# Macaron transformer block: the halves of both layer norms are split before the turn, and DMA transposes turn them in place of TensorE

**Profiler page.** The page is one execution under the profiler, slowest core; times in us unless marked ns, Lnnn a source line. Parts: engine busy times, 40 slices in busy tenths (PEclk is TensorE's granted clock), DMA queues, the critical chain, the costliest instruction groups (busy, mean ns, idle before and its releaser), DMA issues.

```text
span 1253.7 us, 29349 instructions
## 1 busy us (share of the span) xinstructions
PE 1095.7 (87%) x9161; PEld 842.5 (67%) x9161; DVE 1022.8 (82%) x2400; ACT 885.7 (71%) x2155; POOL 924.6 (74%) x1046
## 2 busy tenths in 40 slices
PE   4888999778898888888889888888888888899998
PEld 2554555667787777777777777777777777555555
DVE  5987886788999999999999999999999998533333
ACT  4554565787887878878788787787877887454443
POOL 5643545688888888888888888888888888344443
PEclk9999999999999999999999999999999999999999
DMA  9200000033233322333233323333233323100000
GB/s 326 85 1 1 0 0 1 14 63 63 55 64 63 62 57 57 63 63 57 57 62 63 63 52 61 63 63 58 54 63 63 62 54 64 35 17 33 17 33 33
DMA packets 214034, 67.82 MB, mean 54 GB/s; under 512 B 201200, under 2 KB 212720, under 8 KB 213744
## 3 DMA queue, kind: packets, MB, share of 16 engines
q1 hardware_dynamic: 213568, 67.13, 25.2%
q10 hardware_dynamic: 432, 0.27, 0.1%
HBM read 12.85 MB, written 4.19 MB: 14 GB/s over the span
## 4 chain that ended last, share of the span: by engine, by line
POOL 38%; issue 23%; DVE 11%; PE 6%; ACT 3%; POOLq 1%; DMA 0%; DVEq 0%; ACTq 0%; SPq 0%
POOL SCR L362 13%; POOL SCR L347 11%; POOL SCR L343 9%; POOL SCR L330 5%; PE bank L619 5%; DVE SCR L955 5%; DVE bank L974 3%; ACT SCR L474 1%; DVE ARENA L985 1%; POOL VE L352 1%; DVE NM L974 1%; DVE ARENA L994 1%; ACT SCR L502 1%; PE bank L590 0%; PE bank L580 0%
## 5 line engine op out<-in xcount | busy, mean ns | idle before, releaser
L362 POOL TENSOR_SCALAR SCR<-SCR,RI 128x128 f32<-128x128 f32 (+1 forms) x512 | 278.4, 544 | 42.6 <-DVE RI L990 2.5
L330 POOL TENSOR_TENSOR SCR<-SCR 128x512 f16<-128x512 f32 x128 | 151.3, 1183 | 197.3 <-ACT SCR L425 197.2
L343 POOL TENSOR_TENSOR SCR<-SCR 128x512 f32<-128x512 f32 x160 | 215.0, 1344 | 53.7 <-DVE SCR L955 51.8
L502 ACT ACTIVATE SCR<-bank,NM 128x128 f32<-128x128 f32 (+1 forms) x512 | 208.5, 419 | 47.4 <-DVE NM L974 45.4
L619 PE MATMUL bank<-SCR 128*128 128x128 f16 (+1 forms) x1536 | 158.3, 254 | 87.8 <-POOL SCR L347 82.1
L347 POOL TENSOR_TENSOR SCR<-SCR 128x512 f16<-128x512 f32 x160 | 222.3, 1398 | 10.8 <-ACT SCR L528 0.7
L994 DVE TENSOR_TENSOR ARENA<-SCR,ARENA 128x768 f16<-128x768 f32 x128 | 195.7, 1529 | 10.2 <-ACT ARENA L509 10.2
L825 DVE SCALAR_TENSOR_TENSOR SCR<-SCR,CS,bank 128x512 f32<-128x512 f32 x128 | 95.2, 743 | 127.0 <-PE bank L590 90.2
L619 PE MATMUL bank<-WOH,ARENA 128*128 128x256 f16 x1024 | 194.1, 278 | 2.8 <-DVE X L1017 1.6
L619 PEld LDWEIGHTS bank<-SCR 128*128 128x128 f16 x1536 | 116.0, 100 | 116.4 <-issue 81.3
L474 ACT COPY SCR<-bank 64x512 f32<-64x512 f32 x320 | 185.6, 580 | 6.7 <-PE bank L619 0.8
(11 more groups left out here) (126 smaller groups left out, 2150.3 us busy)
## 6 DMA issues: line engine op xcount, KB each, us to landing
out<-X SPq DMA_DIRECT2D x7, 512.0 KB, 2.9
X<-in_x SPq DMA_DIRECT2D x1, 2560.0 KB, 9.9
ARENA<-in_wq SPq DMA_DIRECT2D x1, 2048.0 KB, 12.9
ARENA<-in_wo SPq DMA_DIRECT2D x1, 2048.0 KB, 18.1
SCR<-ARENA SPq DMA_TRANSPOSE x128, 3.6
X<-in_x SPq DMA_DIRECT2D x3, 512.0 KB, 9.7
X<-in_wu SPq DMA_DIRECT2D x1, 1024.0 KB, 6.9
X<-in_wg SPq DMA_DIRECT2D x1, 1024.0 KB, 8.8
```

The costliest lines, as they stand in the source:

```text
L330: gp.tensor_tensor(HL[:, f % 4, :], H32[:, f % 2, :], HH[:, f % 4, :], ALU.subtract).then_inc(s["hl_done"], 1)
L343: gp.tensor_tensor(QK[:, m, :], M1[:, m, :], M2[:, m, :], ALU.add).then_inc(add, 1)
L362: last = gp.tensor_scalar(EX[:, par, lo:hi], EX[:, par, lo:hi], RI[:, par, c:c + 1], PS, ALU.mult, ALU.mult)
L502: last = act.activation(EX[:, par, 384 * hh + lo:384 * hh + hi], SBK[hh][:, lo:hi], ACT.Exp, bias=NM[:, par, c:c + 1], scale=-1.0, accum_o ...
```

**Old kernel.**

- time, median of 3 runs: 1266.81 us (1255.55, 1267.07, 1266.81)
- profiled execution: time / span: 1255.5 us / 1253.7 us
- busy share of PE, DVE, ACT, POOL: 87%, 82%, 71%, 74%
- granted TensorE clock, mean: 0.973
- PE, DVE, ACT, POOL busy of 50.00 us at 110:160 (first feed-forward layer): 46.59, 42.33, 29.33, 24.52
- PE, DVE, ACT, POOL busy of 200.00 us at 600:800 (attention): 176.28, 186.83, 162.81, 175.34
- PE, DVE, ACT, POOL busy of 80.00 us at 1100:1180 (last feed-forward layer): 79.46, 29.05, 39.84, 35.48

**Task.**

```python
def _layernorm(x, axis=-1, eps=1e-05):
    m = jnp.mean(x, axis=axis, keepdims=True)
    v = jnp.var(x, axis=axis, keepdims=True)
    return (x - m) / jnp.sqrt(v + eps)

# ffn: up = x @ tern(W_up).T ; gate = x @ tern(W_gate).T ; (silu(up) * gate) @ tern(W_down).T
# attention: q, k, v = x @ Wq, x @ Wk, x @ Wv ; rotary(q, k) ; softmax(q @ k.T * scale, causal) @ v
#            * head_scale ; @ Wo
x = x + 0.5 * _L0_ffn_ref(_layernorm(x), W_up, W_gate, W_down)
x = x + _L0_attn_ref(_layernorm(x), Wq, Wk, Wv, Wo, head_scale)
x = x + 0.5 * _L0_ffn_ref(_layernorm(x), W_up, W_gate, W_down)
```

**Change tried.** The normed rows are split where `center` wrote them, with the rows still on the partitions: ACT casts a whole tile of 1024 f32 a partition (512 for a batch in the attention) to the high half in a new buffer `NHL` (`NHL2`), and DVE subtracts it for the low half. One DMA transpose on SyncE's queue, 16 blocks of 128x128 f16 a tile and 8 a batch, then puts both halves turned into `XX`, which takes the place of `XH` and `XL` in another layout. The PE transposes, their PSUM banks and the waits for them go, but for the first tile, which is made as before. The last cross-partition maximum of the attention weights is turned on PE at the end of tile 2 (after its last `up`), and PE no longer waits for the scales made of it before it goes on to tile 3.

```diff
-        XH = sb("XH", [P, DC, TOK], F16)
-        XL = sb("XL", [P, DC, TOK], F16)
+        XX = sb("XX", [P, BATCH * 2 * DC * SEQ], F16)
+        XXB = XX[:, :].rearrange("p (b m) -> p b m", b=BATCH)
+        NHL = sb("NHL", [P, 2, 2, 512], F16)
+        NHL2 = sb("NHL2", [P, 2, 512], F16)
...
-        XN7 = ARENA[:, 4096:5120].rearrange("p (b n) -> p b n", b=4)
+        XN7 = ARENA[:, 4096:5120].rearrange("p (t c s d) -> p t c s d", t=2, c=DC, s=2)
...
-        XN = pieces(6144, 7168, F32, 4)
+        XN = SCR[:, 6144:7168].rearrange("p (t c s d) -> p t c s d", t=2, c=DC, s=2)
...
-        XN2 = pieces(8704, 9216, F32, 2)
+        XN2 = SCR[:, 8704:9216].rearrange("p (c s d) -> p c s d", c=DC, s=2)
...
+        def x_tile(n, part, c):
+
+            return XXB[:, bass.ds(2 * n, 2), part * 512 + c * SEQ:part * 512 + (c + 1) * SEQ]
+
+        def x_rows(b, part, c, lo=0, size=SEQ):
+
+            return XX[:, bass.ds(b * 1024 + (part * 512 + c * SEQ + lo), size)]
...
+            def turn_norm(q, tile, turned):
+
+                if isinstance(q, int):
+                    sp.wait_ge(ln_lo, q)
+                else:
+                    ready = sp.to_reg(q)
+                    sp.wait_ge(consts, 5)
+                    sp.wait_ge(ln_lo, ready)
+                sp.dma_start_transpose(XX[:, bass.ds(tile * 2048, 2048)].rearrange("p (k n) -> p k n", n=P),
+                                       NHL[:, :, :, :].rearrange("p t m n -> p (t m n)")).then_inc(ln_x[turned], 16)
+
+            def turn_rows(e):
+
+                if isinstance(e, int):
+                    sp.wait_ge(a_lo, e + 1)
+                else:
+                    ready = sp.to_reg(e + 1)
+                    sp.wait_ge(consts, 5)
+                    sp.wait_ge(a_lo, ready)
+                sp.dma_start_transpose(XX[:, bass.ds(e * 1024, 1024)].rearrange("p (k n) -> p k n", n=P),
+                                       NHL2[:, :, :].rearrange("p m n -> p (m n)")).then_inc(a_x, 16)
+
+            turn_norm(1, 1, 1)
             sp.wait_ge(tern[0], 4)
             sp.wait_ge(tern[1], 4)
             sp.dma_start(XV[:, 12:32, :], xv[:, 12:32, :]).then_inc(xin[3], 16)
+            with sp.Fori(1, TILES - 1) as n:
+                turn_norm(2 * n, n + 1, 0)
+                turn_norm(2 * n + 1, n - 1, 1)
+            turn_norm(2 * TILES - 2, TILES - 2, 0)
 
             def turn_probs(par):
                 sp.dma_start_transpose(PT[:, par, :, :], PR[:, par, :]).then_inc(pt_t[par], 16)
 
-            for e in range(2):
-                sp.wait_ge(p_lo, e + 1)
-                turn_probs(e)
-            with sp.Fori(1, STEPS // 2) as m:
-                for par in range(2):
-                    ready, used = sp.to_reg(2 * m + par + 1), sp.to_reg(2 * m + par - 1)
-                    sp.wait_ge(consts, 5)
-                    sp.wait_ge(p_lo, ready)
-                    sp.wait_ge(o_done, used)
-                    turn_probs(par)
+            def batch(b):
+                for i in range(PAIRS):
+                    if real(b, i, 3):
+                        e, par = PAIRS * b + i - 3, (i - 3) % 2
+                        if isinstance(e, int):
+                            sp.wait_ge(p_lo, e + 1)
+                            wait(sp, o_done, e - 1)
+                        else:
+                            ready, used = sp.to_reg(e + 1), sp.to_reg(e - 1)
+                            sp.wait_ge(consts, 5)
+                            sp.wait_ge(p_lo, ready)
+                            sp.wait_ge(o_done, used)
+                        turn_probs(par)
+                    if isinstance(b, int) and (b, i) == (0, 3):
+                        turn_norm(2 * TILES - 1, TILES - 1, 1)
+                    if i == 2 and ends(b) is not None:
+                        turn_rows(ends(b))
+
+            batches(sp, batch)
+            turn_rows(BATCH - 1)
...
-            def ln_hi(q, tile, banks=TB):
+            def first_hi():
                 for c in range(DC):
-                    act.wait_ge(ln_t, 2 * q + c + 1)
-                    act.copy(XH[:, c, bass.ds(tile * TILE, TILE)], banks[c][:, :]).then_inc(ln_xh, 1)
+                    act.wait_ge(ln_t0, c + 1)
+                    act.copy(x_tile(0, 0, c), TB[c][:, :].rearrange("p (t n) -> p t n", t=2)).then_inc(ln_xh0, 1)
+
+            def norm_hi(q, turned, times, rows=XN):
+
+                act.wait_ge(ln_xn, 4 * q + 4)
+                wait(act, ln_x[turned], 16 * times)
+                act.copy(NHL[:, :, 0, :], rows.rearrange("p t c s d -> p t (c s d)")).then_inc(ln_hi, 1)
...
+            def rows_hi(e):
+
+                act.wait_ge(a_xn, 2 * e + 2)
+                wait(act, a_x, 16 * e)
+                act.copy(NHL2[:, 0, :], XN2.rearrange("p c s d -> p (c s d)")).then_inc(a_hi, 1)
...
-            def turn(q, rows=XN, banks=TB):
-
-                wait(pe, ln_xl, 2 * q)
+            def first_turn():
+
                 for s in range(SUB):
-                    pe.wait_ge(ln_xn, 4 * q + s + 1)
+                    pe.wait_ge(ln_xn, s + 1)
                 for c in range(DC):
                     for s in range(SUB):
-                        last = pe.transpose(banks[c][:, s * P:(s + 1) * P], rows[:, s, c * P:(c + 1) * P], IDF[:, :])
-                    last.then_inc(ln_t, 1)
+                        last = pe.transpose(TB[c][:, s * P:(s + 1) * P], XN[:, s // 2, c, s % 2, :], IDF[:, :])
+                    last.then_inc(ln_t0, 1)
...
-                pe.wait_ge(ln_xl, 12)
                 pe.transpose(TB[0][:, 0:P], PM4[:, :], IDF[:, :]).then_inc(a_turn, 1)
+
+            def largest_everywhere():
+
                 pe.wait_ge(a_diag, 2)
                 pe.matmul(AMAX, ONES[:, :], AMD[:, :], start=True, stop=True).then_inc(a_tot, 1)
...
+                    if layer == 0 and isinstance(n, int) and (n, f) == (2, 7):
+                        largest()
...
-            largest()
-            pe.wait_ge(a_sc, 1)
+                if n == 1:
+                    pe.wait_ge(ln_x[1], 16)
+                else:
+                    pe.wait_ge(ln_x[0], 16 * (n - 1))
+                ffn(0, n, True)
+            largest_everywhere()
             with pe.Fori(CUT0, TILES - 1) as n:
-                pe.wait_ge(ln_xl, 4 * n - 2)
-                ffn(0, n, ln_jobs(n), True)
-            pe.wait_ge(ln_xl, 4 * TILES - 6)
-            ffn(0, TILES - 1, ln_jobs(TILES - 1), True)
+                pe.wait_ge(ln_x[0], 16 * n - 16)
+                ffn(0, n, True)
+            pe.wait_ge(ln_x[0], 16 * (TILES - 2))
+            ffn(0, TILES - 1, True)
...
-            def turn_rows(e, j):
-
-                if isinstance(e, int) or j:
-
-                    wait(pe, a_xl, 2 * e + j)
-                pe.wait_ge(a_xn, 2 * e + j + 1)
-                for c in range(DC):
-                    last = pe.transpose(RB[:, c * P:(c + 1) * P], XN2[:, j, c * P:(c + 1) * P], IDF[:, :])
-                last.then_inc(row_t, 1)
...
-                        if ends(b) is not None:
-                            pe.wait_ge(a_xl, 2 * ends(b) + 1 + g)
-                        elif isinstance(b, int) and b == 0:
-                            pe.wait_ge(ln_xl, 4 * TILES - 2)
+                        if isinstance(b, int) and b == 0:
+                            pe.wait_ge(ln_x[0], 16 * (TILES - 1))
                         project_v(RB, b, g)
...
+            pe.wait_ge(a_x, 16 * (BATCH - 1))
+            ffn(1, 0, False)
             with pe.Fori(1, TILES) as n:
-                ffn(1, n, [], True)
+                pe.wait_ge(a_x, 16 * BATCH)
+                ffn(1, n, True)
...
             def center(q, tile, rows=XN):
                 ve.wait_ge(ln_rs, q + 1)
-                wait(ve, ln_t, 2 * q)
+                if isinstance(q, int) and q == 1:
+                    ve.wait_ge(ln_t0, DC)
+                else:
+                    wait(ve, ln_lo, q - 1)
                 for s in range(SUB):
-                    ve.tensor_scalar(rows[:, s, :], X[:, bass.ds(tile * (SUB * D) + s * D, D)], MV[:, s, 0:1],
-                                     RSTD[:, s:s + 1], ALU.subtract, ALU.mult).then_inc(ln_xn, 1)
-
-            def ln_lo(q, tile, banks=TB):
+                    ve.tensor_scalar(rows[:, s // 2, :, s % 2, :], X[:, bass.ds(tile * (SUB * D) + s * D, D)].rearrange("p (c d) -> p c d", c=DC),
+                                     MV[:, s, 0:1], RSTD[:, s:s + 1], ALU.subtract, ALU.mult).then_inc(ln_xn, 1)
+
+            def first_lo():
                 for c in range(DC):
-                    cols = bass.ds(tile * TILE, TILE)
-                    ve.wait_ge(ln_xh, 2 * q + c + 1)
-                    ve.tensor_tensor(XL[:, c, cols], banks[c][:, :], XH[:, c, cols], ALU.subtract).then_inc(ln_xl, 1)
+                    ve.wait_ge(ln_xh0, c + 1)
+                    ve.tensor_tensor(x_tile(0, 1, c), TB[c][:, :].rearrange("p (t n) -> p t n", t=2), x_tile(0, 0, c),
+                                     ALU.subtract).then_inc(ln_xl0, 1)
+
```

(107 more changed lines are left out.)

14 lines of the change are left out of this document (5 added, 9 removed).

**Predicted.** The prediction took PE to bound the first and last layers, and a ring of DVE, POOL and ACT the attention. Its terms, 12 + 2 - 1.5 + 1, made about 13 us off: 1252 us, range 1237 to 1267.

**After the run.** The kernel now needs 0.89% more time.

The changed kernel took 1276.78 us (median of 4 executions, 1276.63 to 1277.62) against 1266.88 us (4 executions) of the kernel before: ratio 1.0089, 95% interval 1.0061 to 1.0117. Taken again later, both kernels on one chip, it was 1266.52 us against 1255.62 us: ratio 1.0084, 1.0066 to 1.0102. Either way it is 10 to 11 us slower.

What follows compares the result with a forecast made beforehand.

Steps and rivals of the forecast that it cites:

- 12 us gained in the first layer: First feed-forward layer: about 2 us saved in each of some six tiles, 12 us in all.
- 1.5 lost in the attention: Attention: 0 to 3 us lost, entered in the sum as 1.5, with DVE 0.2 us more a batch.
- The 1 to 2 us forecast for the earlier turn of the attention weights' maximum: First layer: the maximum's earlier turn and the dropped wait for the scales give 1 to 2 us more.
- the ring of engines that paces the attention: Attention: bound by a ring of DVE, POOL and ACT, DVE busiest at 186.83 of 200 us.
- two subtractions of 0.41 us traded for one of about 1.0: Attention, DVE: this trade adds 0.2 us a batch, 3 us in all.
- POOL slowed by SBUF work: Attention: wider DVE work slows POOL, 0.15 us a step, 19 us over 128, about 1273 us; slower by over 1%: 0.08.
- The 1.51 us: Attention: time of DVE's 768-element instruction, from which 1024-element subtractions from SBUF were put at about 2.0 us each.
- the DMA transposes have most of a tile to land: First layer: DMA transposes have most of a tile to land; in the attention, most of a batch.
- its 14 turns and their waits: First layer: 14 turns off PE and 12 us of waits, about 26 us if PE stayed the bound.
- 22.5: First layer: a tile expected to take 22.3 to 22.8 us, against 24.4 before.
- the 2.0 us each that were forecast: First layer: two DVE subtractions of 1024 elements from SBUF, about 2.0 us each, replacing four of 0.68.
- 22.0 were forecast: First layer: DVE's busy time goes from about 20.7 to 22.0 us a tile.

**Why the prediction was wrong.**

**The direction.** The forecast was 1252 us (its terms add up to 13.5 us gained on 1266.8, so to 1253), with 12 us gained in the first layer and 1.5 lost in the attention. Measured were 10 us on top (1.0089 times the kernel before, and 1.0084 when both were timed again). Executions of either kernel fall on two levels 10 to 11 us apart; in traces of the same level the first layer and its passage into the attention lost 2.2 us (6.2 lost in its first tile, 4.0 regained behind it), 14 batches of the attention lost 8.55, and the rest gained 1.0. The 1 to 2 us forecast for the earlier turn of the attention weights' maximum did not show: PE's waits around it were 3.2 us before (1.3, 0.6 and 1.3) and 3.3 after (0.8 and 2.5).

**The main cause: DVE's subtraction for the low half came to read both its inputs from SBUF, and held up POOL's multiplications beside it.** Before, DVE subtracted out of PSUM in two pieces of 0.41 us and POOL's four multiplications of that step took 2.51 us. After, one subtraction of 0.68 us out of SBUF made them 3.04. POOL is in the ring of engines that paces the attention (45% of the chain that ended last in the changed kernel's profile is POOL's), so a batch went from 52.49 to 53.10 us. With DVE's subtraction kept in its place and at its 0.68 us but fed from PSUM, POOL was back at 2.50 us, batches at 52.53 where the level was that of the 52.49 (53.28 against 53.80 on the other), and the excess over the kernel before fell from 10.9 us (1266.5 against 1255.6) to 3.3 (1259.4 against 1256.1). With the attention's whole part undone it was 3.7 us (1259.7 against 1256.1): nothing else of that part costs anything that can be measured. With the DMA transposes of the attention's rows left out instead, POOL's multiplications still took 3.03 us and batches 53.8, as in the changed kernel on the same level.

The Trainium skill, "SBUF — State Buffer", section "Who interferes with whom", says that a DVE instruction with two SBUF inputs contends with a GpSimd instruction that reads SBUF, because its second input comes through the read interface that they share; one with at most one SBUF input, outside the 2-port modes, does not. The runs agree: POOL's four multiplications took 3.04 us beside DVE's subtraction with two SBUF inputs, 2.50 beside one with one.

**The step that failed in the attention.** I counted DVE's busy time: two subtractions of 0.41 us traded for one of about 1.0, so 0.2 us a batch. The instruction took 0.68 us, less than the two that it replaced, and yet a batch grew by 0.6. The cost was not on the engine that got the work but on its neighbour. I did name POOL slowed by SBUF work as the way to a slower kernel, at 0.15 us a step; it measured 0.61 us a batch of 8 steps, 0.08 a step, and should have been in the sum. The 1.51 us that I took for the price of such a subtraction was a mean that already held delays: in the same trace that instruction, of 768 elements, took from 0.96 to 2.08 us, and the new one took 1.22 us for 1024 elements in the first layer and 0.68 for 512 in the attention.

**The step that failed in the first layer: the start.** I wrote that the DMA transposes have most of a tile to land. The rows of tile 1 are normed at the end of tile 0, and their subtraction ended at 45.8 us. The transpose landed 4.5 us behind its issue, at 50.3, and PE had been idle since 42.3: it waited 8.0 us, where it had waited 1.8 for the turn by PE. The granted clock was 0.51 from 50 to 55 us, the lower of the two levels (1.2 GHz, of 2.4); it stood at 0.50 from 45 to 50 us, when PE had no matmul, and at 1.00 in the kernel before in both stretches. Four matmuls took 1.89 us instead of 1.03. The residual of tile 0 started 6.2 us late. With only tile 1 turned by PE again, the time fell by 5.8 us, from 1266.5 to 1260.8 on one chip, and the first layer's last residual started 2.6 to 3.1 us ahead of the kernel before.

**The step that failed in the first layer: the tile.** PE did lose its 14 turns and their waits, but a tile went from 24.4 to 24.05 us, not to 22.5. At its first down product of a tile PE now stands for the residual that frees its output banks: 14.0 us in six waits of 0.7 to 4.2, and 3.1 in a regular tile. The kernel before shows no such wait; it spent 2.2 us a tile on two turns and some 1.7 on their waits (11.8 us in 13), so most of what PE gave up came back as this wait. The wider subtractions did not bring the 2.0 us each that were forecast but 1.22, and DVE was not short of time: it was busy 20.5 us of a tile where 22.0 were forecast, and idle in one tile for POOL's reciprocal root (1.09 and 0.52 us) and for ACT (1.02, 0.54 and 0.23 us). So neither the busy time of DVE nor that of PE (21 to 21.7 us) fills the tile; waits among DVE, ACT, POOL and PE do. Moving the centring of the next tile, with its cast, subtraction and transpose, behind the residual did not help: PE's wait fell only to 2.4 us, a tile took 26.3 us and the kernel 1277.3. Which link would have to go first stays open. One regular tile of the 1265.0 us trace took 24.59 us, with a granted clock of 0.87 and 0.79 in its 5 us stretches from 140 to 150 us, where the kernel before had 1.00; what made it fall there is not shown.

**What was right.** PE's turns and DVE's subtractions out of PSUM went as forecast, the part behind the attention's batch 14 gained 1.0 us, and the added DMA transposes did not disturb those of the probabilities (3.6 us to landing before, 3.7 after).

**A point for the measurement.** The changed kernel has two levels, 0.70 us a batch apart, set by which of POOL and DVE is held up when both start on SBUF at step 0 within 0.05 us of each other (POOL 1.72 and DVE 0.68 us, or 1.15 and 1.66); that the two levels of the kernel before are the same is inferred. The execution with the subtraction fed from PSUM changed sides in two of its batches, 52.53 us instead of 53.28. At the first timing the profiled execution of before was of the lower level and most of its timed ones were of the upper; a bare comparison of the two first traces, 1253.7 and 1275.0 us, shows 21 us of which 11 are this tie.

**What to carry to other kernels.**

When an operand moves from PSUM to SBUF, ask which neighbour it holds off and whether that neighbour is in the ring that sets the pace; a shorter DVE instruction can still lengthen every round. Taking work off a busy PE brings its time only if nothing else ends last at the same place, so look for the wait that the removed work was hiding. For a turn by DMA instead of PE, count the way to landing (4.5 us here) from the moment its input is ready, in the first tile above all, where there is no lead.

**What was unexpected in the hardware.**

At step 0 of a batch POOL's subtraction started 0.01 to 0.05 us ahead of DVE's product, both out of SBUF, in all 123 pairs of the nine traces, and yet it was not always the same one that was held up. Of the 74 pairs with a lead of 0.03 us or less POOL was held up in 70 (POOL 1.72 us and DVE 0.68); of the 49 with 0.04 or more DVE was in 46 (POOL 1.16 and DVE 1.66). So some 0.01 us of lead goes with 0.70 to 0.75 us in a batch; what decides between equal leads is not shown. The outcome settled into a steady rhythm for most or all of an execution, and so gave times 9 to 11 us apart without any difference in the program, on each of two chips.
